# First attention of a two-layer Flamingo block: DMA transposes of the context in place of TensorE transposes and ScalarE copies, and nine of twelve key tiles normalised on ScalarE

## The chip, the cores and the metric

The kernel runs on one core of a Trainium2 chip. The metric is the device time of one execution in microseconds. Three runs of the kernel before took 1739.41 us in the median (1732.79 to 1740.16). The engines are TensorE (PE, with its weight loads as PEld), VectorE (DVE), ScalarE (ACT), GpSimd (POOL) and SyncE (SP), which issues most transfers.

## The reference

A block of two layers over a batch of 32 samples. Each sample has 56 tokens of width 128 (`x`) and 1500 context keys of width 96 (`ctx_768`). Cut to its four steps:

```python
x = x + tanh(g_xattn[0]) * L0_xattn(layernorm(x), ctx)   # one head, width 128, context is layer-normalised
x = x + tanh(g_ffn[0])   * L0_ffn(layernorm(x))          # three dense layers with weights of +1 and -1
x = x + tanh(g_xattn[1]) * L1_xattn(layernorm(x), ctx)   # 16 heads of width 64, context as it is
x = x + tanh(g_ffn[1])   * L1_ffn(layernorm(x))          # mixture of experts, 16 experts, top 4
```

Only the first step matters here:

```python
x1 = layernorm(modality1, ln1_g, ln1_b)
x2 = layernorm(modality2, ln2_g, ln2_b)    # modality2 is the context, 1500 keys
q = x1 @ Wq + bq;  k = x2 @ Wk + bk;  v = x2 @ Wv + bv
attn = softmax(q @ k.T * scaling, axis=-1)
return (attn @ v) @ Wo + bo
```

## The kernel before

The kernel has no planner. Each engine has its own program, written out in order (`block.sync`, `block.gpsimd`, `block.scalar`, `block.vector`, `block.tensor`), and semaphores tie the programs together. The stages follow each other: preparation (weights folded together, two layer norms of `x`), the first attention, the dense layers, the second attention, the mixture of experts.

The first attention folds the weights so that a sample's scores are its context, normalised but neither scaled nor projected, times a matrix `A0` of 97 rows and 56 columns. Row 97 (index `C`) meets a column of ones in the context; into it the kernel writes the negated maximum of each query's scores, so that the exponential needs no shift of its own. One sample is 12 tiles (`J`) of 125 keys (`KP`) by 96 channels. For sample b:

- SP loads the context into `raw[b % 4]` (`load_a`).
- DVE takes the mean and variance of each tile (`stats`, L842, and a chain of small instructions, L849 to L858), POOL raises the variance to the power -0.5 (`rstd_a`, L442).
- The tiles are normalised in place: the first `DJ` = 7 on DVE (L864 and `tensor_scalar`, L867), the other five on ACT (`normalise`, L593).
- ACT casts the sample to bf16 (`nat_hi`, L579), POOL subtracts that from the fp32 value to get an fp16 rest (`nat_lo`, L448). Both have 97 columns a tile, the last one constant.
- PE turns both (`fill_a`, L1247): 24 transposes of 125x97 in four quarters of six, into PSUM banks 4 and 7, and ACT copies each quarter to `T_hi` and `T_lo` (`fill_evac`, L575).
- PE finds the scores' maxima from the high parts alone (`maximum_a`, L1278, three matmuls of 500 columns), DVE reduces them (`maxima_a`, L874, L878), PE turns the result into a row (`shift_a`, L1284), and DVE adds it into `A0_hi` (`row_a`, L884). Only then the scores of sample b may start: PE waits for the semaphore `rowA`.
- PE makes the scores (`scores_a`, L1253 to L1255, 36 matmuls), ACT the exponentials (L608, two halves `exp`), DVE their fp16 rests (L893, `P_lo`), PE the products with the context (`values_a`, L1261 to L1263, 36 matmuls), ACT copies the result to `U0` (L615).

The engines work ahead by different amounts. In its body for sample b, DVE takes the statistics of b + 4, the rests of b, the maxima of b + 1, the row of b + 1 and normalises b + 3. ACT makes the exponentials of b, copies turned quarters of b + 1, normalises and casts b + 2, copies the result of b and the first quarters of b + 2. POOL subtracts for b + 2 and makes the power for b + 4. PE makes the scores of b, turns the low part of b + 1, makes two maxima of b + 1, half of the values of b, the third maximum, the other half, the shift of b + 1, and turns the high part of b + 2. The first and last four samples are written out, those between run in a loop of four bodies (`stage_a_items`).

The second attention already turns its context with DMA transposes (`turn_high`, L360, and `turn_low`, L369), of tiles padded to 128 keys and 128 columns; the pads are set by POOL (L496, L499).

Of the kernel before, what the change touches and what calls it, by code (L numbers as in the profile page):

```python
# [5 lines left out]
def flamingo_two_layer_kernel(nc, a, out):  # L6
# [25 lines left out]
    C1 = C + 1  # L32
# [5 lines left out]
    DJ = 7  # L38
# [26 lines left out]
    NATW = C1 + 1  # L65

    ctx = ExitStack()
    with ctx:
# [27 lines left out]
        work = sb("work", [128, 2 * J * C + 5 * (J * NATW // 2) + 5 * (J * 128 // 2) + QN + QN // 2])  # L96
# [12 lines left out]
        nat_hi = [carve(J * NATW // 2, bf16, KP).rearrange("p (j c) -> p j c", j=J) for _ in range(2)]  # L109
        nat_lo = [carve(J * NATW // 2, fp16, KP).rearrange("p (j c) -> p j c", j=J) for _ in range(2)]  # L110
        T_hi = [carve(J * 64, bf16).rearrange("p (j k) -> p j k", j=J) for _ in range(2)]
        T_lo = [carve(J * 64, fp16).rearrange("p (j k) -> p j k", j=J) for _ in range(2)]
        P = [carve(HQ, rows=KP) for _ in range(4)]
        P_lo = [carve(HQ // 2, fp16, KP) for _ in range(4)]
# [8 lines left out]
        carve = carver(work[:, :], 2 * J * C + 4 * (J * NATW // 2) + 4 * J * 64)  # L123
# [3 lines left out]
        for _ in range(2):  # L127
# [6 lines left out]
        carve = carver(work[:, :], 2 * J * C + 4 * (J * NATW // 2) + 4 * J * 64)  # L134
# [54 lines left out]
        nat_hi += [part(J * NATW // 2, bf16, KP).rearrange("p (j c) -> p j c", j=J) for _ in range(2)]  # L189
        nat_lo += [part(J * NATW // 2, fp16, KP).rearrange("p (j c) -> p j c", j=J) for _ in range(2)]  # L190
# [53 lines left out]
            stA smA rsA shA x2 x2s natA_hi natA_lo fillA fevA maxA redA negA mtA rowA qkA expA ploA pvA uA  # L244
# [73 lines left out]
        def _(eng):  # L318
# [11 lines left out]
            with eng.Fori(1, NB // 4) as i:  # L330
                for k in range(4):
                    load_a(4 * i + k, k)
# [66 lines left out]
        def _(eng):  # L399
# [9 lines left out]
            for k in range(4):  # L409
                eng.memset(nat_hi[k][:, :, C:C1], 1.0).then_inc(s["const"], 1)  # L410
                eng.memset(nat_lo[k][:, :, C:C1], 0.0).then_inc(s["const"], 1)
            for k in range(2):
                eng.memset(T_hi[k], 0.0).then_inc(s["const"], 1)
                eng.memset(T_lo[k], 0.0).then_inc(s["const"], 1)
            eng.memset(mneg0[:, :], 0.0).then_inc(s["const"], 1)
            eng.memset(A0_hi[:, TOK:TOK + 128], 0.0).then_inc(s["const"], 1)
            n += 1 + 1 + 12 + 2
            eng.wait_ge(s["const"], n)
            for t in (idf, idb, idh):
# [6 lines left out]
               .then_inc(s["const"], 1)  # L426

# [16 lines left out]
            def low_part(b, k, hi, lo):  # L444
# [3 lines left out]
                eng.tensor_tensor(nat_lo[k][:, :, 0:C], src, nat_hi[k][:, :, 0:C], ALU.subtract)\  # L448
# [11 lines left out]
            rstd_a(1, 1)  # L460
            low_a(0, 0)
# [86 lines left out]
        def _(eng):  # L548
# [23 lines left out]
            def fill_evac(src_bank, q, k, sig):  # L572
                T, dt = (T_hi, bf16) if q < 2 else (T_lo, fp16)
                src = bank16(src_bank, dt)[0:C1, 0:6 * 128].rearrange("p (j k) -> p j k", j=6)
                eng.activation(T[k][0:C1, 6 * (q % 2):6 * (q % 2) + 6, 0:KP], src[:, :, 0:KP], ACT.Copy)\  # L575
                   .then_inc(sig, 1)

            def high_part(k, sig):
                eng.activation(nat_hi[k][:, :, 0:C], raw[k].rearrange("p (j c) -> p j c", j=J), ACT.Copy)\  # L579
                   .then_inc(sig, 1)  # L580


            def fill_a(b, k, quarters):
                for q in quarters:
                    eng.wait_ge(s["fillA"], 4 * b + q + 1)
                    fill_evac((4, 7)[q % 2], q, k % 2, s["fevA"])
# [16 lines left out]
            def body_a(b, k):  # L603
# [5 lines left out]
                if later(b, 1):  # L609
                    fill_a(b + 1, (k + 1) % 4, (2, 3))  # L610
# [5 lines left out]
                if later(b, 2):  # L616
                    fill_a(b + 2, (k + 2) % 4, (0, 1))
# [4 lines left out]
            fill_a(0, 0, (0, 1, 2, 3))  # L622
            fill_a(1, 1, (0, 1))
# [538 lines left out]
        def _(eng):  # L1162
            eng.wait_ge(s["x_in"], 16)
            eng.wait_ge(s["const"], 27)
# [78 lines left out]
            def fill(dst_bank, q, k, sig):  # L1243
                src, ident, dt = (nat_hi[k], idb, bf16) if q < 2 else (nat_lo[k], idh, fp16)
                dst = bank16(dst_bank, dt)
                for i in range(6):
                    mm = eng.transpose(dst[0:C1, 128 * i:128 * i + KP], src[:, 6 * (q % 2) + i, 0:C1],  # L1247
                                       ident[0:KP, 0:KP])
                mm.then_inc(sig, 1)

# [8 lines left out]
            def values(dst, k, j, slot, c0, width, sig):  # L1259
                hi = P[slot].bitcast(bf16)[:, 2 * c0 + 1:2 * (c0 + width):2]  # L1260
                eng.matmul(dst, nat_hi[k][:, j, 0:C1], hi, start=(j == 0), stop=False)  # L1261
                eng.matmul(dst, nat_lo[k][:, j, 0:C1], hi, start=False, stop=False)
                mm = eng.matmul(dst, nat_hi[k][:, j, 0:C1], P_lo[slot][:, c0:c0 + width], start=False,  # L1263
# [5 lines left out]
            def fill_a(b, k, quarters):  # L1269
                for q in quarters:  # L1270
# [30 lines left out]
            def body_a(b, k):  # L1301
# [15 lines left out]
                if later(b, 2):  # L1317
                    fill_a(b + 2, (k + 2) % 4, (0, 1))
# [303 lines left out]
```

## Time and profile before

| | us |
|---|---|
| median of three runs (lowest, highest) | 1739.41 (1732.79, 1740.16) |
| profiled execution | 1733.94 |
| its span, first to last instruction | 1731.9 |
| first attention, first row L884 to last | 92.5 to 398.3 |
| busy over the span: PE, DVE, ACT, POOL | 1572.8, 1279.0, 854.3, 611.7 |

The span is what the trace shows; the execution's own time has some 2 us around it. A busy time is the union of an engine's instructions, so a busy PE is not PE at its peak, and a DVE instruction that waits for a port counts as busy all the while. In the timelines a start is in us from the span's start, "x5" are five instructions merged into one row with the time from the first start to the last end, and in brackets stands how long the engine had idled and what released it.

### The profile page before, as it was taken

Reading aid. Unit: us, or ns where it says so; the run is one execution under the profiler, and the core shown is the slowest. Engines: PE = TensorE matmul, PEld = TensorE weight load, DVE = VectorE, ACT = ScalarE, POOL = GpSimd, SP = SyncE. Lnnn points to the kernel's source line nnn. Section 1 sums busy time; section 2 is a strip of 40 time slices with the busy share of each in tenths; the row PEclk is TensorE's granted clock in tenths of the full one; section 3 lists DMA queues with packets and bytes.
Section 4 is the critical chain, followed back from the end, with each engine's and each line's share of the span. In section 5 each row is a group of like instructions: output and inputs, shape, how many; then the busy total and the mean of one; then the engine's idle time right before and its main releaser. Section 6 shows DMA issues by size and latency. Waiting matters only on the chain.

```text
span 1731.9 us, 40348 instructions
## 1 busy us (share of the span) xinstructions
PE 1572.8 (91%) x16017; PEld 1082.4 (62%) x16017; DVE 1279.0 (74%) x2697; ACT 854.3 (49%) x1567; POOL 611.7 (35%) x704
## 2 busy tenths in 40 slices
PE   6677777777998999999999999999999999998787
PEld 5556666665464666666666666666666666755333
DVE  4699999994588777777777777777777777613885
ACT  0366667664473455554555545555455554511222
POOL 2344444442062333343333433334343343310233
PEclk9766666668998999999999999999999999998899
DMA  6011111101001212112221222212112121000000
GB/s 174 6 62 57 56 61 55 53 27 47 0 1 32 55 36 59 36 44 54 41 57 33 49 49 39 59 33 49 49 42 56 33 53 31 11 1 1 0 11 11
DMA packets 123299, 70.34 MB, mean 41 GB/s; under 512 B 107596, under 2 KB 114828, under 8 KB 123148
## 3 DMA queue, kind: packets, MB, share of 16 engines
q1 hardware_dynamic: 120400, 65.92, 15.4%
q10 hardware_dynamic: 2748, 2.29, 0.5%
q8 instruction: 109, 1.79, 0.4%
q14 instruction: 42, 0.34, 0.1%
HBM read 42.09 MB, written 0.92 MB: 25 GB/s over the span
## 4 chain that ended last, share of the span: by engine, by line
PE 78%; DVE 13%; issue 5%; ACT 1%; DMA 1%; POOL 1%; ACTq 0%; DVEq 0%; SPq 0%; POOLq 0%
PE ps L1438 9%; PE ps L1440 9%; PE ps L1439 9%; PE ps L1410 8%; PE ps L1456 6%; PE ps L1458 6%; PE ps L1457 6%; PE ps L1502 3%; DVE st L842 2%; DVE mx L987 2%; PE ps L1247 2%; DVE mx L874 2%; PE ps L1227 2%; PE ps L1278 2%; PE ps L1467 1%
## 5 line engine op out<-in xcount | busy, mean ns | idle before, releaser
L987 DVE TENSOR_REDUCE mx<-ps 128x1 f32<-128x500 f32 x672 | 452.2, 675 | 185.1 <-PE ps L1410 184.2
L680 ACT ACTIVATE spare<-ps 125x448 f32<-125x448 f32 x512 | 278.8, 545 | 266.4 <-PE ps L1440 259.4
L482 POOL TENSOR_TENSOR spare<-spare 125x256 f16<-125x256 f32 x256 | 157.1, 614 | 429.2 <-DVE spare L1006 429.2
L1439 PE MATMUL ps<-AU,work 96*128 96x448 bf16 x768 | 271.7, 354 | 0.0
L1440 PE MATMUL ps<-AU,work 97*128 97x448 f16 x768 | 271.4, 353 | 0.0
L1438 PE MATMUL ps<-AU,work 97*128 97x448 bf16 x768 | 271.0, 353 | 0.0
L1410 PE MATMUL ps<-work,AU 96*128 96x500 bf16 x672 | 256.8, 383 | 4.7 <-DVE mx L987 3.2
L1006 DVE TENSOR_TENSOR spare<-spare 125x640 f16<-125x640 f32 x256 | 220.3, 860 | 47.8 <-ACT spare L680 47.8
L1456 PE MATMUL ps<-work,spare 125*128 125x97 bf16 x1792 | 252.1, 207 | 0.0
L1458 PE MATMUL ps<-work,spare 125*128 125x97 bf16 x1792 | 251.7, 207 | 0.0
L680 ACT ACTIVATE work<-ps 125x448 f32<-125x448 f32 x256 | 139.4, 544 | 144.2 <-PE ps L1440 137.9
L1456 PEld LDWEIGHTS ps<-work,spare 125*128 125x128 bf16 x1792 | 175.3, 98 | 23.8
L1458 PEld LDWEIGHTS ps<-work,spare 125*128 125x128 f16 x1792 | 174.8, 98 | 0.0
L482 POOL TENSOR_TENSOR work<-work 125x256 f16<-125x256 f32 x128 | 78.5, 614 | 204.1 <-DVE work L1006 204.1
L1456 PE MATMUL ps<-work 125*128 125x97 bf16 x896 | 126.1, 207 | 0.0
L1458 PE MATMUL ps<-work 125*128 125x97 bf16 x896 | 125.9, 207 | 0.0
L1457 PE MATMUL ps<-Mh_hi,spare 125*128 125x96 f16 x896 | 125.6, 206 | 0.0
L1457 PE MATMUL ps<-Mh_lo,spare 125*128 125x96 f16 x896 | 125.6, 206 | 0.0
L1440 PEld LDWEIGHTS ps<-AU,work 97*128 97x128 bf16 x768 | 75.5, 98 | 72.1 <-issue 0.7
L1439 PEld LDWEIGHTS ps<-AU,work 96*128 96x128 f16 x768 | 74.6, 97 | 66.6 <-issue 0.9
L1006 DVE TENSOR_TENSOR work<-work 125x640 f16<-125x640 f32 x128 | 104.5, 816 | 7.2 <-ACT work L680 7.2
L575 ACT ACTIVATE work<-ps 97x750 f16<-97x750 f16 (+1 forms) x128 | 95.0, 795 | 29.9 <-PE ps L1247 29.6
(264 smaller groups left out, 3656.2 us busy)
## 6 DMA issues: line engine op xcount, KB each, us to landing
work<-in_ctx_dram SPq DMA_DIRECT2D x48, 562.5 KB
AU<-in_ctx_dram SPq DMA_DIRECT2D x16, 562.5 KB
AU<-in_x_dram SPq DMA_DIRECT2D x1, 896.0 KB, 5.7
out_dram<-work SPq DMA_DIRECT2D x4, 224.0 KB, 2.5
AU<-in_L_xattn_Wq_dram ACTq DMA_DIRECT2D x1, 512.0 KB, 6.6
AU<-in_L_xattn_Wo_dram ACTq DMA_DIRECT2D x1, 512.0 KB, 10.3
wg<-in_L_ffn_w_gate_dram SPq DMA_DIRECT2D x1, 512.0 KB, 10.1
wu<-in_L_ffn_w_up_dram SPq DMA_DIRECT2D x1, 512.0 KB, 11.5
```

Source lines behind the costliest of these rows:

```text
L482: eng.tensor_tensor(cP_lo[u % 3][:, QD:QN], cP[u % 3][:, QD:QN], cP[u % 3].bitcast(bf16)[:, 2 * QD + 1:2 * QN:2], ALU.subtract).then_inc(s ...
L575: eng.activation(T[k][0:C1, 6 * (q % 2):6 * (q % 2) + 6, 0:KP], src[:, :, 0:KP], ACT.Copy)\
L680: eng.activation(cP[u % 3][:, HQ * h:HQ * h + HQ], ps[0:KP, (2 * u + h) % 3, 0:HQ], ACT.Exp)\
L987: eng.tensor_reduce(mx[:, t, c:c + 1], ps[:, 5 + m % 2, 0:KC], AX.X, ALU.max).then_inc(s["redC"], 1)
L1006: eng.tensor_tensor(cP_lo[u % 3][:, 0:QD], cP[u % 3][:, 0:QD], cP[u % 3].bitcast(bf16)[:, 1:2 * QD:2], ALU.subtract)\
L1410: eng.matmul(ps[:, 5 + m % 2, 0:KC], AUhi[0:C, b, 128 * t:128 * t + 128], cT_hi[b % 3][0:C, 4 * c:4 * c + 4, 0:KP], start=True, stop=True) ...
L1438: eng.matmul(dst, cT_hi[b % 3][0:C1, j, :], hi, start=True, stop=False)
L1439: eng.matmul(dst, cT_lo[b % 2][0:C, j, :], hi[0:C], start=False, stop=False)
L1440: eng.matmul(dst, cT_hi[b % 3][0:C1, j, :], lo, start=False, stop=True).then_inc(s["qkC"], 1)
L1456: eng.matmul(dst, w, cn_hi[b % 3][0:KP, j, 0:C1], start=first, stop=False, skip_group_check=True)
L1457: eng.matmul(dst[:, 0:C], w, cn_lo[b % 2][0:KP, j, 0:C], start=False, stop=False, skip_group_check=True)
L1458: mm = eng.matmul(dst, cP_lo[u % 3][:, 128 * t:128 * t + 128], cn_hi[b % 3][0:KP, j, 0:C1], start=False, stop=last, skip_group_check=True)
```

## The change

The context tiles get 128 columns and 128 rows like those of the second attention (`NATW` = 128, buffers laid out anew). POOL pads them once: zeros in rows 96 to 127, then ones (high) or zeros (low) in columns 96 to 127, 16 memsets in place of 12 smaller ones; ACT and POOL wait for `padA` before their first cast and subtraction. The transposes on PE and the copies on ACT are gone; SP issues two DMA transposes a sample, `turn_a(b + 2)`, between loads. PE's maxima wait for the high one (`turnHA`) and the scores for the low one (`turnLA`). `DJ` goes from 7 to 3. SP's loop is written out, the loops of the other engines make five turns in place of six, and the last eight samples are written out.

```diff
-    DJ = 7
+    DJ = 3
-    NATW = C1 + 1
+    NATW = 128
-            with eng.Fori(1, NB // 4 - 1) as i:
+            with eng.Fori(1, NB // 4 - 2) as i:
...
-            for b in range(NB - 4, NB):
+            for b in range(NB - 8, NB):
...
+            def turn_a(b, k):
+                eng.wait_ge(s["natA_hi"], b + 1)
+                wait(eng, s["turnHA"], 16 * b)
+                wait(eng, s["qkA"], 2 * b - 2)
+                eng.dma_start_transpose(T_hi[k % 2], nat_hi[k].rearrange("p j c -> p (j c)")).then_inc(s["turnHA"], 16)
+                eng.wait_ge(s["natA_lo"], b + 1)
+                wait(eng, s["turnLA"], 16 * b)
+                eng.dma_start_transpose(T_lo[k % 2], nat_lo[k].rearrange("p j c -> p (j c)")).then_inc(s["turnLA"], 16)
+            def body_a(b, k):
+                if later(b, 5):
+                    load_a(b + 5, (k + 1) % 4)
+                if later(b, 2):
+                    turn_a(b + 2, (k + 2) % 4)
...
+            eng.wait_ge(s["const"], 15)
+            for k in range(4):
+                eng.memset(nat_hi[k][96:128, :, :], 0.0).then_inc(s["padA"], 1)
+                eng.memset(nat_lo[k][96:128, :, :], 0.0).then_inc(s["padA"], 1)
+            eng.wait_ge(s["padA"], 8)
+            for k in range(4):
+                eng.memset(nat_hi[k][:, :, C:128], 1.0).then_inc(s["padA"], 1)
+                eng.memset(nat_lo[k][:, :, C:128], 0.0).then_inc(s["padA"], 1)
...
             def body_a(b, k):
...
-                if later(b, 1):
-                    fill_a(b + 1, (k + 1) % 4, (2, 3))
                 if later(b, 2):
                     normalise(b + 2, (k + 2) % 4)
                     high_a(b + 2, (k + 2) % 4)
                 eng.wait_ge(s["pvA"], b + 1)
                 eng.activation(U0[0:C1, bass.ds(b * S, S)], ps[0:C1, 3, 0:S], ACT.Copy).then_inc(s["uA"], 1)
-                if later(b, 2):
-                    fill_a(b + 2, (k + 2) % 4, (0, 1))
...
             def maximum_a(b, k, c):
-                eng.wait_ge(s["fevA"], 4 * b + (1 if c == 0 else 2))
+                if c == 0:
+                    eng.wait_ge(s["turnHA"], 16 * b + 16)
...
                 eng.wait_ge(s["rowA"], b + 1)
-                eng.wait_ge(s["fevA"], 4 * b + 4)
+                eng.wait_ge(s["turnLA"], 16 * b + 16)
```

Line numbers in the orders of the changed kernel are its own. On SP, at the start of the first attention, the kernel before issues loads alone, in a loop of four; its last two and the end of the loop:

```order
L327 ISA [waits s_natA_lo]
L327 DMA AU<-in_ctx_dram 125x1152
L327 ISA [waits s_natA_lo]
L327 DMA AU<-in_ctx_dram 125x1152
L330 REGISTER_ALU
L330 COMPARE_AND_BRANCH
```

The changed kernel, from the first transposes to those of the third sample (L334 the high part, L337 the low one, L328 a load):

```order
L334 DMA_TRANSPOSE work<-work 128x12x128 [waits s_natA_hi]
L337 DMA_TRANSPOSE work<-work 128x12x128 [waits s_natA_lo]
L328 DMA work<-in_ctx_dram 125x1152 [waits s_natA_lo]
L334 DMA_TRANSPOSE work<-work 128x12x128 [waits s_turnHA,s_natA_hi]
L337 DMA_TRANSPOSE work<-work 128x12x128 [waits s_turnLA,s_natA_lo]
L328 DMA work<-in_ctx_dram 125x1152 [waits s_natA_lo]
L334 DMA_TRANSPOSE work<-AU 128x12x128 [waits s_qkA,s_turnHA,s_natA_hi]
L337 DMA_TRANSPOSE work<-AU 128x12x128 [waits s_turnLA,s_natA_lo]
```

Each load now stands behind a low transpose, each high transpose behind a load.

On ACT, the body of the first sample before, from its exponentials (L608) to those of the next (`work` and `AU` hold the context buffers, `ps` is PSUM):

```order
L608 ACTIVATE work<-ps 125x336 x2
L575 ACTIVATE work<-ps 97x6x125 x2
L593 ACTIVATE AU<-AU 125x96 x5
L579 ACTIVATE AU<-AU 125x12x96
L615 ACTIVATE AU<-ps 97x56
L575 ACTIVATE work<-ps 97x6x125 x2
L608 ACTIVATE work<-ps 125x336 x2
```

The same body in the changed kernel:

```order
L618 ACTIVATE work<-ps 125x336 x2
L603 ACTIVATE AU<-AU 125x96 x9
L594 ACTIVATE AU<-AU 125x12x96
L623 ACTIVATE AU<-ps 97x56
L618 ACTIVATE work<-ps 125x336 x2
```

The copies of the turned quarters are gone on both sides of the normalisation, which has nine instructions in place of five.

On PE, between the last scores of the second sample (L1255) and its first values (L1261 to L1263), before:

```order
L1255 MATMUL ps<-AU,work 128x56
L1247 MATMUL ps<-idh,AU 97x125 x12
L1278 MATMUL ps<-work,AU 128x500 x2
L1261 MATMUL ps<-work 97x56
L1262 MATMUL ps<-work 97x56
L1263 MATMUL ps<-work 97x56
```

And in the changed kernel (L1252 the last scores, L1270 the maxima):

```order
L1252 MATMUL ps<-AU,work 128x56
L1270 MATMUL ps<-work,AU 128x500 x2
L1258 MATMUL ps<-work 97x56
L1259 MATMUL ps<-work 97x56
L1260 MATMUL ps<-work 97x56
```

The maxima follow the scores directly.

## Rows read from the trace of the kernel before

**Rows 1.** The page: its span, and busy time, share and instructions of each engine.

```profile
span 1731.9 us, 40348 instructions
...
PE 1572.8 (91%) x16017; PEld 1082.4 (62%) x16017; DVE 1279.0 (74%) x2697; ACT 854.3 (49%) x1567; POOL 611.7 (35%) x704
```

**Rows 2.** Windows, first attention: busy us (instructions) by engine, clock, DMA share, GB/s.

```profile
260.00:303.00 43.00, 33.06 (x429) 28.17 (x428) 39.98 (x143) 30.11 (x58) 18.18 (x8) 0.68 0.15 55
```

**Rows 3.** Line L884: instructions, ns shortest/median/longest, first and last start, forms.

```profile
L884 DVE TENSOR_TENSOR AU<-ps,AU x32: 178/180/180, 92.5 to 398.3; 1x56 bf16 x24, 1x56 bf16<-1x56 bf16 x8
```

**Rows 4.** Timeline, DVE, end of the stage: start, duration in us, engine, line, operation.

```profile
377.54 0.18 DVE L884 TENSOR_TENSOR AU<-ps,AU 1x56 bf16 x1
```

**Rows 5.** Timeline, DVE, one sample in the loop.

```profile
244.04 0.18 DVE L884 TENSOR_TENSOR AU<-ps,AU 1x56 bf16 x1
...
244.34 1.76 DVE L867 TENSOR_SCALAR work<-work,AU 125x96 f32<-125x96 f32 x7
246.02 1.05 DVE L842 BATCH_NORM_STATS2 st<-AU 125x6 f32<-125x96 f32 x6
246.99 0.91 DVE L893 TENSOR_TENSOR work<-work 125x336 f16<-125x336 f32 x2
247.82 0.57 DVE L842 BATCH_NORM_STATS2 st<-AU 125x6 f32<-125x96 f32 x3
248.31 1.24 DVE L874 TENSOR_REDUCE mx<-ps 56x1 f32<-56x500 f32 x2
250.25 0.67 DVE L874 TENSOR_REDUCE mx<-ps 56x1 f32<-56x500 f32 x1 [0.70 <-PE ps L1278]
...
251.81 2.27 DVE L851 TENSOR_TENSOR AU<-st 125x12 f32<-125x12 f32 x1
...
254.68 0.18 DVE L884 TENSOR_TENSOR AU<-ps,AU 1x56 bf16 x1
```

**Rows 6.** Timeline, ACT, the same sample.

```profile
246.48 0.45 ACT L608 ACTIVATE work<-ps 125x336 f32<-125x336 f32 x1 [0.39 <-PE ps L1255]
247.15 1.48 ACT L575 ACTIVATE work<-ps 97x750 f16<-97x750 f16 x2 [0.21 <-PE ps L1247]
248.51 1.89 ACT L593 ACTIVATE work<-work,AU 125x96 f32<-125x96 f32 x5
250.50 1.16 ACT L579 ACTIVATE work<-work 125x1152 bf16<-125x1152 f32 x1
```

**Rows 7.** Timeline, POOL, the same sample.

```profile
251.74 2.31 POOL L448 TENSOR_TENSOR work<-work 125x1152 f16<-125x1152 f32 x1 [5.38 <-ACT work L579]
```

**Rows 8.** Timeline, PE, the same sample: transposes, maxima, first values, third maximum.

```profile
246.26 1.48 PE L1247 MATMUL ps<-idh,work 125*97 125x125 f16 x12
247.53 1.04 PE L1278 MATMUL ps<-work,AU 97*128 97x500 bf16 x2
248.37 0.25 PE L1261 MATMUL ps<-work,AU 125*97 125x56 bf16 x1
249.84 0.38 PE L1278 MATMUL ps<-work,AU 97*128 97x500 bf16 x1
```

**Rows 9.** Timeline, DVE, an earlier sample.

```profile
102.20 2.05 DVE L864 SCALAR_TENSOR_TENSOR AU<-AU 125x12 f32<-125x12 f32 x1
```

**Rows 10.** Line L360, the high transposes of the second attention on SP's queue.

```profile
L360 SPq DMA_TRANSPOSE work<-work x32: 1414/1433/2457, 409.7 to 1447.9; - x32
...
DMA to landing us min/median/max: 3.6/3.7/4.8
```

**Rows 11.** Timeline, DVE, the first sample's maxima.

```profile
89.85 1.25 DVE L874 TENSOR_REDUCE mx<-ps 56x1 f32<-56x500 f32 x2
```

**Rows 12.** Timeline, ACT, the first sample's normalisation.

```profile
77.25 1.90 ACT L593 ACTIVATE work<-work,AU 125x96 f32<-125x96 f32 x5 [6.53 <-DVE AU L864]
```

**Rows 13.** Timeline, POOL, preparation.

```profile
43.99 3.96 POOL L432 TENSOR_TENSOR rstd<-rstd,nhalf 112x4 f32<-112x4 f32 x4 [34.38 <-DVE rstd L817]
```

**Rows 14.** Timeline, POOL, pads of the second attention.

```profile
402.52 4.01 POOL L496 MEMSET work<- 32x1536 bf16 x3 [7.78 <-ACT AU L615]
```

More of the change, by code:

```diff
@@ L108, in flamingo_two_layer_kernel @@
         raw = [carve(J * C, rows=KP) for _ in range(2)]
-        nat_hi = [carve(J * NATW // 2, bf16, KP).rearrange("p (j c) -> p j c", j=J) for _ in range(2)]
-        nat_lo = [carve(J * NATW // 2, fp16, KP).rearrange("p (j c) -> p j c", j=J) for _ in range(2)]
+        nat_hi = [carve(J * 64, bf16).rearrange("p (j c) -> p j c", j=J) for _ in range(2)]
+        nat_lo = [carve(J * 64, fp16).rearrange("p (j c) -> p j c", j=J) for _ in range(2)]
         T_hi = [carve(J * 64, bf16).rearrange("p (j k) -> p j k", j=J) for _ in range(2)]
         T_lo = [carve(J * 64, fp16).rearrange("p (j k) -> p j k", j=J) for _ in range(2)]
-        P = [carve(HQ, rows=KP) for _ in range(4)]
-        P_lo = [carve(HQ // 2, fp16, KP) for _ in range(4)]
+        P = [carve(PW, rows=KP) for _ in range(4)]
+        P_lo = [carve(PW // 2, fp16, KP) for _ in range(4)]
         carve = carver(work[:, :], 2 * J * C)
@@ L132, in flamingo_two_layer_kernel @@
         rc = carve(QT)
-        carve = carver(work[:, :], 2 * J * C + 4 * (J * NATW // 2) + 4 * J * 64)
+        carve = carver(work[:, :], 2 * J * C + 7 * J * 64 + 48)
         xh2 = carve(TOK // 2, bf16)
@@ L188, in flamingo_two_layer_kernel @@
         raw += [part(J * C, rows=KP) for _ in range(2)]
-        nat_hi += [part(J * NATW // 2, bf16, KP).rearrange("p (j c) -> p j c", j=J) for _ in range(2)]
-        nat_lo += [part(J * NATW // 2, fp16, KP).rearrange("p (j c) -> p j c", j=J) for _ in range(2)]
+        nat_hi += [part(J * 64, bf16).rearrange("p (j c) -> p j c", j=J) for _ in range(2)]
+        nat_lo += [part(J * 64, fp16).rearrange("p (j c) -> p j c", j=J) for _ in range(2)]
         sm = [part(6 * J, rows=KP).rearrange("p (n j) -> p n j", n=6) for _ in range(2)]
@@ L327, in load_a @@
                 eng.dma_start(raw[k], ctx_v[b]).then_inc(s_rawA[k], 16)
+            def turn_a(b, k):
[11 more added lines that the diff above has]
+                    turn_a(b + 2, (k + 2) % 4)
             for b in range(4):
                 load_a(b, b)
-            with eng.Fori(1, NB // 4) as i:
-                for k in range(4):
-                    load_a(4 * i + k, k)
+            turn_a(0, 0)
+            load_a(4, 0)
+            turn_a(1, 1)
+            for b in range(NB):
+                body_a(b, b % 4)
             def rows_of(t, span, n):
@@ L408, in _ @@
             eng.memset(spread[:, :], 0.0).then_inc(s["const"], 1)
[L409 to L414, printed above, removed]
             eng.memset(mneg0[:, :], 0.0).then_inc(s["const"], 1)
             eng.memset(A0_hi[:, TOK:TOK + 128], 0.0).then_inc(s["const"], 1)
-            n += 1 + 1 + 12 + 2
+            n += 1 + 1 + 2
             eng.wait_ge(s["const"], n)
@@ L460, in _ @@
             rstd_a(1, 1)
+            eng.wait_ge(s["padA"], 16)
             low_a(0, 0)
@@ L569, in _, with high_part @@
                 eng.activation(A0_hi[0:C1, cols_of(g)], ps[0:C1, g, 0:GT], ACT.Copy).then_inc(s["a0hi"], 1)
[L572 to L575, printed above, removed]
+            def high_part(k, sig):
+                eng.activation(nat_hi[k][0:KP, :, 0:C], raw[k].rearrange("p (j c) -> p j c", j=J), ACT.Copy)\
                    .then_inc(sig, 1)
[L578 to L586, printed above, removed]
             def normalise(b, k):
@@ L1240, in _ @@
                    .then_inc(s["a0"], 1)
[L1243 to L1249, printed above, removed]
             def scores(dst, T, j, hi, lo, sig):
```

31 lines of the change are left out of this document (10 added, 21 removed).

## The prediction

> **What bounds the kernel now.** I first read the page: PE is busy 91% of the span and DVE 74% [rows 1], a mean over unlike stages. So I asked for the busy time of the first attention, the only stage that the change touches besides the preparation, by a window: there DVE is busy 39.98 of 43.00 us, PE 33.06, ACT 30.11, POOL 18.18, TensorE is granted 0.68, between its two levels of 1.2 and 2.4 GHz, and the DMA engines are 0.15 busy [rows 2]. A sample's beat is told by L884, the DVE instruction that writes the row of maxima without which PE can't start the sample's scores ("the row" from here on): 32 of them, the first at 92.5, the last at 398.3 [rows 3], and the 29th, the last one of the steady part, at 377.54 [rows 4]. That makes (377.54 - 92.5) / 28 = 10.18 us a sample, and 20.8 us for the last three.
>
> One sample in order of time shows the loop [rows 5 to 8]; I count from the row at 244.04. Scores fill PE until 246.26 (+2.22), then come twelve transposes, and only at 247.53 (+3.49) the first maximum matmul. The third maximum starts on DVE at 250.25, 2.72 later, after 0.70 of idling for PE. Behind it, DVE works through three statistics and the small chain L849 to L858 before the next row, and there L851 takes 2.27 us, where as small an instruction as L884 takes 0.18 [rows 3]: POOL's subtraction L448 (2.31) has started at 251.74. The next row is at 254.68. So the stage has two coupled limits: PE's order from row to third maximum, and a DVE that must pass the small chain before POOL blocks it or wait for POOL's end.
>
> **Which DVE instructions are blocked.** All 32 L884 took 178 to 180 ns [rows 3], whatever POOL did; L864, the next instruction, took 2.05 us at 102.20 [rows 9]. L884 has one operand in PSUM, L849 to L864 have theirs in SBUF. So I let a row pass and block L849 to L867. In the Trainium skill, SBUF — State Buffer, "Who interferes with whom", DVE and GpSimd share one port pair, whoever starts first holds it for the whole instruction, and a DVE instruction with at most one SBUF input outside the two-port modes doesn't contend; the trace agrees, with 180 ns at most for L884. If the row were blocked too, the first of the two samples below would cost 9.99 us in place of 7.43.
>
> **The change, part by part.** Of a sample PE loses 24 transposes, ACT four PSUM copies and DVE four of seven L867; ACT gains four L593, SP two DMA transposes.
>
> DVE: 7 L867 take 1.68 us from their start to the next instruction's, 0.24 each [rows 5], so DVE loses 0.96.
>
> DMA: the second attention runs the same transpose (12 tiles, 128x12x128), 3.6 / 3.7 / 4.8 us from issue to landing [rows 10]. I take 3.7. The lower bound is the 1.4 us that the issue alone takes there; the upper is 9.6 (one transpose behind another, each at the longest 4.8), since in the second attention they come tens of us apart and here three transfers fall into 9 us. I take the value of the nearest row and keep the rest for the rivals. The Trainium skill, VectorE: DVE Perf Modes, "The three transpose paths", gives the DMA path 1309 ns for one 128x128 bf16 tile against TensorE's 390 ns and advises TensorE. Twelve tiles one after another would by that be an estimated 15.7 us, and the stage would run at some 14 us a sample; the row of 3.7 us for twelve speaks against it.
>
> ACT: from the second exponential's start (246.48, +2.44) the evacuations (247.15) go, so the first L593 starts at +2.77 (an instruction starts about 0.1 before the row of the one ahead ends). Five L593 take 1.99 to the cast L579 [rows 6], nine 1.99 + 4 x 0.37 = 3.47. The cast then starts at +6.24, and POOL's L448 1.24 later, as from 250.50 to 251.74 [rows 6, 7]: it blocks DVE from +7.48 to +9.79.
>
> *First sample* (DVE not blocked at its start). The first maximum moves from +3.49 to +2.22, by PE the third is on DVE at 2.22 + 2.72 = +4.94 [rows 8]. DVE by itself: the second P_lo waits for the second exponential, +2.94; 0.42, three statistics 0.49, two maxima 1.24 [rows 5]: the third maximum at +5.09, which is the later. L851 starts 1.56 behind it (250.25 to 251.81), and from it to the row it is 0.18 + 0.60 (254.68 less L851's end at 254.08): the row is at 5.09 + 1.56 + 0.78 = **+7.43**. The chain's last instruction starts 0.2 before that, 0.26 before POOL's block. L864 behind the row is caught and waits to +9.79.
>
> *Second sample* (from its own row). L864 goes on at 9.79 - 7.43 = +2.36; three L867 end at 3.17, six statistics (0.97) 4.14, two P_lo (0.83) 4.97, three statistics 5.46, two maxima 6.70. PE's values wait for the first P_lo (4.56) and would give the third maximum at 4.62 + 1.47 + 0.41 = 6.50 [rows 8], so it is DVE's 6.70. L849, 1.37 later at +8.07, stands inside the block (+7.48 to +9.79): the row is at 9.79 + 0.19 + 0.78 = **+10.76**. The next sample is like the first.
>
> The transpose of the high part is issued at +7.46 of the sample before and lands 3.7 later at +11.2, that is +3.7 in a second sample and +0.4 in a first one. In the second PE waits 1.5 us with its maxima, 2.22 to 3.7, but the values behind them wait for P_lo anyway (3.7 + 2 x 0.42 = 4.56). What is queued behind the wait on PE costs nothing while that holds. The low part's transpose has until the next scores: issued at about +9.9, landed at +13.6 against a row at 18. On SP a sample's load now stands behind the low transpose ahead of it, both freed by the same subtraction.
>
> Pair: 7.43 + 10.76 = 18.19, **9.1 a sample**, 1.09 less (10.18 - 9.09); 28 x 1.09 = **-30.5 us**.
>
> Start: the first row comes 2.63 after the first maximum (89.85 to 92.5) [rows 11]. Now the first L593 at 77.25 [rows 12] + 3.47 + 1.16 for the cast + 0.1 gives the issue at 82.0, landing 85.7, first maximum on DVE 0.64 later at 86.35, row at 89.0: **-3.5 us**.
>
> End: without statistics the last three rows take 20.8 now. In the new order the first is PE's, 2.22 + 2.72 + 1.2 = 6.1; the second waits for its transpose, +11.2 - 6.1 = +5.1, and lands at 9.0; the third is 6 again: 21.1, **+0.3**.
>
> At nothing: POOL's sixteen pad memsets, the dearer eight 1.34 each [rows 14], at most 21 us; POOL idles 34.38 us before its first power at 43.99 [rows 13], which covers them. Without the cover it would be the few us that they reach past 43.99. Four more samples stand outside the loops, and SP's loop is written out: no row prices that; between -2 and +2, taken as 0.
>
> Sum: -30.5 - 3.5 + 0.3 = **-33.7**. The profiled execution took 1733.94 (span 1731.9, 2.0 around it), so 1700.2; it lies 5.5 below the median 1739.41 and above the lowest of the runs, and I add half of that: **1703 us**.
>
> **The rivals.** (a) *The transposes land late, slower than before.* If a high transpose lands 5.9 us or more after its issue, 7.46 + 5.9 - 10.75 puts the first sample's maxima at +2.6, the small chain meets the block there too, and every sample is a second one: 10.75, +0.57 x 28 = +16; with the start 1.6 earlier and 4 more at the end some +18, **1755**. For it: three transfers in 9 us where there was one load, on the queue of one engine. Against it: 4.8 at the longest of 32 [rows 10], and DMA engines that are 0.15 busy now [rows 2]. Any other delay of that size in cast, issue or landing does the same. 12%. The figure of the page on transposes would be this rival with a landing of 15.7, (7.46 + 15.7 + 2.72 + 2.34) / 2 = 14.1 a sample and some 1840 us; after the row of 3.7 I give it 1 of the 12.
>
> (b) *The block catches the chain in every sample.* The lead is only 0.26 us. If L858 is caught, the row is at 9.79 + 0.2 = 10.0, and 28 x 0.18 = 5 is all that the steady part gives: **1728**. For it: in the sample shown the block starts 0.07 before L851, in the middle of the chain. Against it: both chains, ACT's to the block and DVE's to L858, hang on the same second exponential, so PE's speed doesn't move the lead. 12%.
>
> (c) *It goes better.* DVE's own work in the sample shown is 10.64 - 0.70 idle - 2.09 blocked = 7.85, less 0.96 = 6.89; with half a block, 1.15, 8.04 is the floor. My walk has PE at 1.2 GHz throughout (500 columns in 0.42 us), and the granted mean is above that. At 8.4 a sample: 28 x 1.78 = 50, **1683**; at the floor 1673. 15%.
>
> **How the numbers follow.** Forecast 61% (1692 to 1714), (a) 12%, (b) 12%, (c) 15%. The range 1680 to 1730 leaves out (a), the edge of (b) and the best of (c), under 2 in 10. What this kernel's measurement can tell from no change is 0.5%, 8.7 us. Faster: forecast, (c) and 5 of (b)'s 12, 81%; same: the other 7%; slower: (a), 12%.
>
> **What would show it.** In the new profile: the rows in a short and a long step by turns (7.4 and 10.8), 9.1 in the mean; the first at 89; the high transposes at 3.7 from issue to landing; in every second sample DVE's L864 blocked some 2 us, in the other one L849 to L851; PE's maxima right behind the scores. It is wrong if the landing is above 5.9, if every sample has a blocked small chain, or if PE waits for the transposes with its values.

## The result, and the profile after

The changed kernel took 1710.93 us in the median of four runs (1707.71 to 1715.23); the kernel before, on the same chip, 1736.1 (1731.61 to 1740.16). The ratio is 0.9857, 95% interval [0.9817, 0.9897]: 1.4% faster, 8 us above the forecast of 1703 and inside the range.

The page after: span, and busy time of each engine, against [rows 1].

```profile
span 1711.7 us, 38389 instructions
...
PE 1534.8 (90%) x15249; PEld 1045.0 (61%) x15249; DVE 1248.1 (73%) x2569; ACT 807.6 (47%) x1567; POOL 621.8 (36%) x708
```

The window of [rows 2] after, with the same columns (last three: granted clock, DMA share, GB/s):

```profile
260.00:303.00 43.00, 31.41 (x372) 26.47 (x373) 39.67 (x140) 26.93 (x64) 20.94 (x10) 0.50 0.66 147
```

The line of the row instruction after, now L889, against [rows 3]:

```profile
L889 DVE TENSOR_TENSOR AU<-ps,AU x32: 178/180/181, 89.5 to 376.3; 1x56 bf16 x20, 1x56 bf16<-1x56 bf16 x12
```

The span is 20.2 shorter. The clock sits at the lower level, 0.50 or 1.2 GHz, where it was 0.68; the DMA engines are 0.66 busy where they were 0.15. The 29th row stands at 351.24, so the steady part takes (351.24 - 89.53) / 28 = 9.35 us a sample against 10.18.

Three samples in order of time, VectorE after, against [rows 5] and [rows 9] (start, duration, engine, line; in brackets the idle time ahead):

```profile
231.42 0.18 DVE L889 TENSOR_TENSOR AU<-ps,AU 1x56 bf16 x1
231.63 0.17 DVE L869 SCALAR_TENSOR_TENSOR AU<-AU 125x12 f32<-125x12 f32 x1
...
237.43 0.67 DVE L879 TENSOR_REDUCE mx<-ps 56x1 f32<-56x500 f32 x1 [1.03 <-PE ps L1270]
...
238.80 2.36 DVE L854 TENSOR_TENSOR AU<-st 125x12 f32<-125x12 f32 x1
...
241.94 0.18 DVE L889 TENSOR_TENSOR AU<-ps,AU 1x56 bf16 x1
...
248.59 0.18 DVE L854 TENSOR_TENSOR AU<-st 125x12 f32<-125x12 f32 x1
...
249.57 0.18 DVE L889 TENSOR_TENSOR AU<-ps,AU 1x56 bf16 x1
249.78 2.06 DVE L869 SCALAR_TENSOR_TENSOR AU<-AU 125x12 f32<-125x12 f32 x1
...
257.63 1.68 DVE L854 TENSOR_TENSOR AU<-st 125x12 f32<-125x12 f32 x1
...
260.09 0.18 DVE L889 TENSOR_TENSOR AU<-ps,AU 1x56 bf16 x1
```

POOL after, its subtractions L468 in the same stretch, against [rows 7]:

```profile
238.76 2.36 POOL L468 TENSOR_TENSOR work<-work 125x1152 f16<-125x1152 f32 x1 [5.02 <-ACT work L594]
...
249.45 2.37 POOL L468 TENSOR_TENSOR AU<-AU 125x1152 f16<-125x1152 f32 x1 [5.20 <-ACT AU L594]
...
256.91 2.36 POOL L468 TENSOR_TENSOR AU<-AU 125x1152 f16<-125x1152 f32 x1 [2.87 <-ACT AU L594]
```

The middle sample (241.94 to 249.57, 7.63) is the forecast's first one: the small chain starts before the block, and the block then catches L869 behind the row (2.06). The next (10.52) is its second one: L854 is caught at 257.63. The sample ahead of them (231.42 to 241.94, 10.52) was not forecast. Nothing blocks it at its start; its third maximum comes late, after 1.03 of idling for TensorE, and so L854 starts 0.04 behind the block. Over the steady part the order is mostly long, long, short. In the ten short samples the chain's last instruction, L863, starts only 0.03 to 0.11 before the block (here at 249.35, the block at 249.45).

The DMA issues on SP's queue, from its timeline after (L334 a high transpose, L328 a load; the duration is that of the issue alone):

```profile
224.70 0.79 SPq L328 DMA_DIRECT2D AU<-in_ctx_dram  x1
228.20 2.00 SPq L334 DMA_TRANSPOSE work<-work  x1
...
233.51 0.47 SPq L328 DMA_DIRECT2D work<-in_ctx_dram  x1
238.71 1.76 SPq L334 DMA_TRANSPOSE work<-work  x1
...
242.64 0.84 SPq L328 DMA_DIRECT2D work<-in_ctx_dram  x1
249.40 1.42 SPq L334 DMA_TRANSPOSE work<-AU  x1
```

The landings of all L334 after, from their line, against [rows 10]:

```profile
DMA to landing us min/median/max: 3.6/4.3/8.6
```

One by one, the transpose of 228.20, issued 3.5 behind a load, took 6.0 to land; that of 238.71, 5.2 behind one, 4.3; that of 249.40, 6.8 behind one, 3.6. The first of these serves the long sample at 231.42.

### The profile page after: what moved, and what is told of

It is laid out like the page before. It is cut to its first block, busy times and chain, and to the rows that moved or that the text cites. A ratio compares the mean times of both kernels' runs of the same rounds, so it can differ in the third digit from the quotient of the medians.

```text
span 1711.7 us, 38389 instructions
## 1 busy us (share of the span) xinstructions
PE 1534.8 (90%) x15249; PEld 1045.0 (61%) x15249; DVE 1248.1 (73%) x2569; ACT 807.6 (47%) x1567; POOL 621.8 (36%) x708
## 4 chain that ended last, share of the span: by engine, by line
PE 77%; DVE 10%; DMA 5%; ACT 4%; issue 3%; POOL 1%; ACTq 0%; SPq 0%; DVEq 0%; POOLq 0%
PE ps L1424 9%; PE ps L1425 9%; PE ps L1426 9%; PE ps L1396 8%; PE ps L1442 6%; PE ps L1444 6%; PE ps L1443 6%; PE ps L1488 3%; DMA work<-work 2%; DVE mx L992 2%; PE ps L1270 2%; PE ps L1232 2%; PE ps L1453 1%; DMA work<-AU 1%; ACT work L603 1%
## 5 line engine op out<-in xcount | busy, mean ns | idle before, releaser
L1250 PE MATMUL ps<-AU,work 97*128 (+1 forms) x384 | 57.4, 227 | 62.5 <-DVE AU L889 62.5
## 6 DMA issues: line engine op xcount, KB each, us to landing
work<-in_ctx_dram SPq DMA_DIRECT2D x48, 562.5 KB
AU<-in_ctx_dram SPq DMA_DIRECT2D x16, 562.5 KB
```

Of the source, the lines that this page charges most:

```text
L1250: eng.matmul(dst, T_hi[T][0:C1, j, :], hi, start=True, stop=False)
```

## The experiments

Each kernel was timed beside the kernel before on its chip. The steady part is measured as above, first row to 29th row.

| kernel | first, 29th row | us a sample | median us | ratio to before, interval |
|---|---|---|---|---|
| before | 92.48, 377.54 | 10.18 | | |
| after | 89.53, 351.24 | 9.35 | 1710.93 | 0.9857 [0.9817, 0.9897] |
| e1, no loads | 92.03, 343.61 | 8.99 | 1701.57 | 0.9797 [0.9781, 0.9814] |
| e2, short block | 88.03, 335.38 | 8.83 | 1695.61 | 0.9759 [0.9743, 0.9775] |
| e3, transposes alone | 92.29, 345.95 | 9.06 | 1702.76 | 0.9814 [0.9781, 0.9847] |
| e4, three tiles alone | 91.85, 366.46 | 9.81 | 1729.82 | 0.9962 [0.9947, 0.9978] |
| f1, ACT early | 94.35, 327.61 | 8.33 | 1683.72 | 0.9668 [0.9636, 0.9699] |
| f2, f1 unrolled | 95.43, 326.54 | 8.25 | 1684.94 | 0.9692 [0.9657, 0.9727] |
| f3, nine tiles | 92.82, 332.72 | 8.57 | 1692.18 | 0.9727 [0.9700, 0.9754] |
| f4, load on ACT | 91.34, 352.76 | 9.34 | 1719.55 | 0.9886 [0.9858, 0.9915] |
| g1, f1 without loads | 90.57, 316.66 | 8.07 | 1675.57 | 0.9657 [0.9613, 0.9700] |
| g2, before, ACT early | 92.11, 343.78 | 8.99 | 1696.69 | 0.9765 [0.9724, 0.9806] |
| g3, g2 with cast first | 92.42, 318.49 | 8.07 | 1676.16 | 0.9658 [0.9613, 0.9702] |
| g4, f1, low part on PE | 94.65, 343.07 | 8.87 | 1705.25 | 0.9819 [0.9779, 0.9859] |

### e1: no loads

```diff
-                if later(b, 5):
-                    load_a(b + 5, (k + 1) % 4)
...
-            load_a(4, 0)
```

The statistics, which waited for the load, now wait for the subtraction of the sample that had the buffer before.

> The changed kernel without the context loads after the first four samples (each buffer is normalised again, so the work on it stays, but the output is not the reference's). Theory A: a high transpose that is issued while the load ahead of it on SP's queue is still under way lands 2 us later, and that makes a third, needless long sample. Without loads all high transposes then land in 3.6 to 4.0 us, the samples go by turns short and long (7.5 and 10.5) as I had forecast, 9.0 to 9.1 a sample in place of 9.35, and the kernel is 7 to 10 us faster than the changed one (about 1702). Rival B: the transposes are slow because two of them a sample fill the DMA engines, or for what the other engines do: landings stay at 4.3 in the median with 6 and more at the longest, and the time is that of the changed kernel within 3 us.

The rows alternate, mostly 7.4 and 10.5. VectorE of e1, two samples:

```profile
207.63 0.18 DVE L889 TENSOR_TENSOR AU<-ps,AU 1x56 bf16 x1
207.84 2.06 DVE L869 SCALAR_TENSOR_TENSOR AU<-AU 125x12 f32<-125x12 f32 x1
...
215.68 1.69 DVE L854 TENSOR_TENSOR AU<-st 125x12 f32<-125x12 f32 x1
...
218.15 0.18 DVE L889 TENSOR_TENSOR AU<-ps,AU 1x56 bf16 x1
...
224.63 0.18 DVE L854 TENSOR_TENSOR AU<-st 125x12 f32<-125x12 f32 x1
...
225.58 0.18 DVE L889 TENSOR_TENSOR AU<-ps,AU 1x56 bf16 x1
```

The third long sample is gone, and the high transposes land in 3.6 in the median. So the load makes them late, and the late ones make the third sample.

### e2: a short block

```diff
-                eng.tensor_tensor(nat_lo[k][0:KP, :, 0:C], src, nat_hi[k][0:KP, :, 0:C], ALU.subtract)\
+                eng.tensor_tensor(nat_lo[k][0:KP, 0:1, 0:C], src[:, 0:1, :], nat_hi[k][0:KP, 0:1, 0:C], ALU.subtract)\
```

> The changed kernel with POOL's subtraction cut to one of the twelve tiles (the other eleven low parts are left zero, so the output is a little off). Theory A has POOL's block of DVE as what separates a long sample (10.5) from a short one (7.5): with a block of some 0.3 us in place of 2.36 no chain is caught for long, and the samples are bound by the path from cast over transpose to the maxima, 7.5 to 8.3 each, so the steady part takes 28 to 50 us less and the kernel 1660 to 1685. Rival C: the long samples come from PE at 1.2 GHz and the wait for the transposes, the block being only where DVE happens to stand: 9 us a sample or more, less than 10 us gained.

Behind the first sample (11.0) none takes more than 9.6, so the block makes the long ones; but the time missed the expected 1660 to 1685. In the loop samples take 8.4 to 9.5, because now every cast comes soon enough behind a load: the high transposes land in 4.5 in the median. TensorE's waits in e2, 180 to 300 (total, times, longest):

```profile
PE ps L1271 <- DMA work<-work: 7.4, 7, 1.3
PE ps L1271 <- DMA work<-AU: 6.8, 7, 1.2
```

That is 1.0 a sample for a high transpose. The expectation had the path over the transpose as the bound, but not that a load would slow it in every sample.

### e3 and e4: one part of the change alone

```diff
-    DJ = 3
+    DJ = 7
```

> The changed kernel with seven key tiles on DVE again and five on ScalarE: the DMA transposes alone. By my walk ScalarE's cast ends 1.4 us earlier after the row, so POOL blocks DVE from about +6.0 to +8.3, DVE comes to its small chain later (+6.9) and is caught in every sample: a row every 9.2 to 9.4 us, none short, the kernel within 5 us of the changed one: the move of four tiles to ScalarE buys nearly nothing and all the gain is the transposes'. Rival D: DVE's relief is the gain and the transposes give only the time on ScalarE: 10 us a sample and 1728 or more.

e4 is the kernel before with the opposite edit.

> The kernel before with three tiles on DVE and nine on ScalarE, TensorE transposes and ScalarE copies kept: the other half of the change alone. ScalarE then has two exponentials, four copies, nine tiles, the cast and the result, some 8.7 us a sample plus its waits, and the cast comes 1.4 us later: by theory A 10.0 to 10.5 a sample, the time of the kernel before within 8 us, perhaps slower. Rival D: some 9.3 a sample, 20 us or more faster than before.

The transposes alone give all of the gain and perhaps more: e3's steady part is shorter by 0.29 a sample and its last three rows take 20.9 in place of 25.1. The two intervals overlap, so the times alone don't prove e3 faster than the changed kernel; they show no gain from the four tiles either. In e3 the cast comes four normalisations earlier, and in every sample of the steady part the block holds up L854, which takes 1.2 to 1.5 in the loop (VectorE of e3):

```profile
262.82 1.23 DVE L854 TENSOR_TENSOR AU<-st 125x12 f32<-125x12 f32 x1
...
264.84 0.18 DVE L889 TENSOR_TENSOR AU<-ps,AU 1x56 bf16 x1
265.05 0.17 DVE L869 SCALAR_TENSOR_TENSOR AU<-AU 125x12 f32<-125x12 f32 x1
```

A sample of 9.06 is a little less than the 9.2 to 9.4 expected.

Without the transposes, as in e4, three tiles on VectorE gain 0.4%; a sample takes 9.81, between the 10.0 to 10.5 expected and rival D's 9.3. The later cast moves the block past the small chain, onto VectorE's next normalisations. But the chain then waits 0.76 a sample for ScalarE's nine (15.2 over 20 samples from 100 to 300), and TensorE's transposes of the high part, which wait for the cast too, now stand behind the row: in the loop the scores start 1.0 to 1.6 behind it, where it was 0.5.

### f1 and f3: moving the block

f1 is e3 with ScalarE's five normalisations ahead of the exponentials:

```diff
             def body_a(b, k):
+                if later(b, 2):
+                    normalise(b + 2, (k + 2) % 4)
                 for u in range(2):
...
                 if later(b, 2):
-                    normalise(b + 2, (k + 2) % 4)
                     high_a(b + 2, (k + 2) % 4)
```

> The changed kernel with seven tiles on VectorE (as e3), and ScalarE's five normalisations put before the sample's exponentials in place of behind them (the statistics they need are ready at the row). In e3 ScalarE idles 3 us between the row and the first exponential; so the cast starts at about +3.4 from the row in place of +4.7, POOL's subtraction runs from about +4.5 to +6.9, in place of +5.9 to +8.3, beside three statistics, the three maxima (an operand in PSUM) and three more statistics, none of which it blocked so far. Theory (where the block falls decides): no L854 to L863 is blocked, 7.7 to 8.0 us a sample in place of 9.06, some 1670 us. Rival 1 (the exponentials come 0.95 later, and with them the second P_lo, the values and the third maximum): 8.5 to 9.0, 1687 to 1700. Rival 2 (statistics are blocked too): 9.0 and more, 1702 or slower.

f3 only sets `DJ = 9` in the changed kernel.

> The changed kernel with nine tiles on VectorE and three on ScalarE. The cast comes 6 x 0.37 = 2.2 us earlier than with three on VectorE, so POOL's subtraction runs from about +5.3 to +7.6. If where the block falls decides, it catches only the end of the small chain, every sample alike: 8.5 to 8.7 us a sample, some 1690 us, faster than e3 (9.06) although VectorE has 0.5 more work a sample. If VectorE's or ScalarE's work decides: VectorE 7.85 + 0.48 of its own plus a whole block of 2.3, 10.3 a sample, 1737; slower than e3 in any case.

f3 took the time that was expected, 8.57 a sample, but by luck: the block doesn't catch the end of its small chain, it ends about where the chain starts. POOL and VectorE of f3:

```profile
260.75 2.37 POOL L468 TENSOR_TENSOR work<-work 125x1152 f16<-125x1152 f32 x1 [2.79 <-ACT work L594]
```

```profile
263.12 0.18 DVE L854 TENSOR_TENSOR AU<-st 125x12 f32<-125x12 f32 x1
```

Nothing of the chain is held up from the first row on, and the sample is VectorE's own work, 8.3, and 0.21 of idling for the third maximum. In f1 no instruction of the small chain is blocked from the first row on either. VectorE of f1:

```profile
257.11 1.24 DVE L880 TENSOR_REDUCE mx<-ps 56x1 f32<-56x500 f32 x2
258.57 0.67 DVE L880 TENSOR_REDUCE mx<-ps 56x1 f32<-56x500 f32 x1 [0.23 <-PE ps L1271]
...
259.35 0.56 DVE L848 BATCH_NORM_STATS2 st<-AU 125x6 f32<-125x96 f32 x3
259.95 0.18 DVE L855 TENSOR_TENSOR AU<-st 125x12 f32<-125x12 f32 x1
```

And POOL of f1:

```profile
256.96 2.37 POOL L468 TENSOR_TENSOR work<-work 125x1152 f16<-125x1152 f32 x1 [1.80 <-ACT work L594]
```

The subtraction ends at 259.33. Beside it the three maxima and the end of three statistics ran in their usual times, and L848 and L855 behind it start free. The mechanism held, but 8.33 a sample and 1683.72 us are short of the 7.7 to 8.0 and 1670. Most samples take 8.0 to 8.3, five 8.7 to 9.5. The window of f1 from 100 to 300:

```profile
100.00:300.00 200.00, 158.33 (x1836) 130.06 (x1835) 184.11 (x817) 92.52 (x216) 111.85 (x49) 0.50 1.02 164
```

By this measure the DMA engines are as good as full (a share of 1.02; f2 shows 0.94 at 166 GB/s), and the high transposes land in 6.7 in the median. g1 below asks what that costs.

### f2: no loops

```diff
-            for b in range(4):
-                body(b, b)
-            with eng.Fori(1, NB // 4 - 2) as i:
-                for k in range(4):
-                    body(4 * i + k, k)
-            for b in range(NB - 8, NB):
+            for b in range(NB):
                 body(b, b % 4)
```

> f1 with all 32 samples of the first attention written out on every engine, no loop. In the loops the first scores matmul starts 0.50 us behind the row, in the written-out samples 0.24. If PE's order from row to third maximum is the bound of f1, 0.26 x 20 = 5 us less than f1; if VectorE is the bound (idle 0.2 a sample in e3), 0 to 2 less. Fetching four times the instructions could cost something: up to +3.

8.25 against 8.33 a sample, and no difference between the times. The earlier scores gain nothing: with VectorE as the beat, TensorE's values wait for P_lo instead.

### f4: the load on another queue

```diff
-                if later(b, 5):
-                    load_a(b + 5, (k + 1) % 4)
...
+                if later(b, 5):
+                    eng.wait_ge(s["natA_lo"], b + 2)
+                    eng.dma_start(raw[(k + 1) % 4], ctx_v[b + 5]).then_inc(s_rawA[(k + 1) % 4], 16)
                 if later(b, 2):
                     normalise(b + 2, (k + 2) % 4)
```

> The changed kernel (three tiles on VectorE), with the load of sample b + 5 issued on ScalarE's queue behind the second exponential, not on SP's between the transposes. Theory A1 (a transpose waits in its queue for the load ahead of it): the high transposes land 3.6 to 3.9 us after their issue in all samples, rows by turns short and long; the issue costs ScalarE some 0.3 to 0.8 us, which moves cast and block as much, so 9.1 to 9.5 a sample, 1703 to 1715. Theory A2 (load and transpose share the DMA engines, whatever the queue): landings of 4.3 to 6 us stay, since load and transpose still overlap, and a third long sample or long samples only, 9.4 to 10.5, 1712 to 1745.

Not faster than the changed kernel: 1719.55 lies in A2's range. A low transpose in the chain of waits of f4 (start, us to landing):

```profile
241.28 9.85 DMA work<-work
```

The load's issue on ScalarE's queue, from the timeline of f4:

```profile
241.54 0.27 ACTq L619 DMA_DIRECT2D work<-in_ctx_dram  x1
```

The transpose was issued 0.26 before the load, on a queue of its own, and took 9.85 to land instead of 3.7. So a load slows a transpose beside it whatever the queue (A2). The high ones landed in 4.4 in the median, 8.2 at the longest. The third long sample, though, is gone, as A1 had it: the rows go by turns, in the loop mostly 10.9 and 7.4, and 9.34 a sample lies in A1's range. This low transpose lands 1.3 behind the row at 249.79, and there the scores wait for it.

### g1: f1 without loads

The edit is e1's, on f1.

> f1 without the context loads after the first four (every later sample computes on what its buffer then holds, so the output is not the reference's). In f1 the DMA engines are 0.97 busy over the steady part and PE's maxima wait 0.43 a sample for their transposes, which land 6.6 us after the issue. Theory (the transfers are f1's bound: load and two transposes together some 8.1 us a sample): without loads the high transposes land in 3.6 to 4.3, that wait goes, and VectorE's own 7.85 is the beat: 7.7 to 7.95 a sample, 1668 to 1675 us. Rival (a loop's late start and PE's order are the bound, transfers only fill the time): 8.05 to 8.3, 1678 to 1685.

The high transposes land in 3.6 in the median, TensorE no longer waits for them, and the samples of more than 8.2 are gone. So the transfers cost f1 0.26 a sample (8.33 - 8.07), some 7 us, by the traces; the times, taken on different chips, don't differ beyond their intervals. The theory's beat was missed, and 8.07 lies where the rival had it: the rows come every 8.03 in the loops, as VectorE, 7.83 busy, idles 0.20 for TensorE's third maximum at 1.2 GHz. VectorE of g1:

```profile
259.90 0.18 DVE L890 TENSOR_TENSOR AU<-ps,AU 1x56 bf16 x1
...
265.60 0.67 DVE L880 TENSOR_REDUCE mx<-ps 56x1 f32<-56x500 f32 x1 [0.20 <-PE ps L1271]
...
267.93 0.18 DVE L890 TENSOR_TENSOR AU<-ps,AU 1x56 bf16 x1
```

### g2 and g3: the kernel before, ScalarE's order alone

g2 is the kernel before with f1's edit; g3 also casts before it copies the low quarters:

```diff
+                if later(b, 2):
+                    normalise(b + 2, (k + 2) % 4)
                 for u in range(2):
...
-                if later(b, 1):
-                    fill_a(b + 1, (k + 1) % 4, (2, 3))
                 if later(b, 2):
-                    normalise(b + 2, (k + 2) % 4)
                     high_a(b + 2, (k + 2) % 4)
+                if later(b, 1):
+                    fill_a(b + 1, (k + 1) % 4, (2, 3))
```

> The kernel before, with TensorE's transposes and seven tiles on VectorE, and only ScalarE's five normalisations put before the exponentials. The cast then starts at about +4.6 from the row in place of +6.5, POOL's subtraction runs from +5.9 to +8.2, and the small chain, from +7.8, loses 0.5 in place of 2.1. Theory (where the block falls decides, also without the DMA transposes): 9.0 to 9.3 a sample in place of 10.18, some 1708 to 1714. Rival (the TensorE transposes are the bound, as the change takes for granted): 9.9 to 10.2, 1732 to 1740.

> g2 with ScalarE's cast also ahead of its copies of the low quarters, so the subtraction runs from about +4.5 to +6.8 and the small chain from +7.8 is not blocked. Theory: the row follows PE's order alone, 6.21 + 1.56 + 0.78 = 8.55 a sample, 28 x 1.63 = 46 less than before, some 1692: nearly f1, with no DMA transpose. Rival (the low quarters, copied later, hold up TensorE's transposes of the next sample): 9.0 to 9.5, 1705 to 1720.

g2 took 8.99 a sample, at the edge of its expectation, but 1696.69 us, under the 1708 expected. g3 is the fastest kernel here that leaves nothing out, level with f1, 3.4% faster than before and clearly ahead of the changed kernel (0.9702 at most against 0.9817 at least), with no DMA transpose in this stage. POOL of g3:

```profile
251.22 2.28 POOL L448 TENSOR_TENSOR work<-work 125x1152 f16<-125x1152 f32 x1 [2.08 <-ACT work L579]
```

VectorE of g3, the sample around it:

```profile
246.83 0.18 DVE L885 TENSOR_TENSOR AU<-ps,AU 1x56 bf16 x1
...
251.12 1.82 DVE L875 TENSOR_REDUCE mx<-ps 56x1 f32<-56x500 f32 x3
...
253.05 0.56 DVE L843 BATCH_NORM_STATS2 st<-AU 125x6 f32<-125x96 f32 x3
253.65 0.18 DVE L850 TENSOR_TENSOR AU<-st 125x12 f32<-125x12 f32 x1
...
254.61 0.18 DVE L885 TENSOR_TENSOR AU<-ps,AU 1x56 bf16 x1
```

The block ends at 253.50, the chain starts at 253.65, and VectorE idles nowhere from row to row, 7.78. That is less than the 8.55 expected, since TensorE ran faster in this sample; in every third one, 8.3, its transposes take as long as in [rows 8]. The window of g3 from 100 to 300:

```profile
100.00:300.00 200.00, 158.71 (x2512) 133.85 (x2510) 191.69 (x853) 165.30 (x328) 114.72 (x51) 0.86 0.20 73
```

At the clock that was granted here, the transposes that the change removed fit beside VectorE's work.

### g4: low parts on TensorE

```diff
-                eng.dma_start_transpose(T_lo[k % 2], nat_lo[k].rearrange("p j c -> p (j c)")).then_inc(s["turnLA"], 16)
...
+                if later(b, 2):
+                    low_back(b + 2, (k + 2) % 4)
...
                 if later(b, 1):
                     shift_a(b + 1)
+                if later(b, 2):
+                    low_turn(b + 2, (k + 2) % 4)
```

`low_turn` are the twelve transposes on TensorE, `low_back` the two copies on ScalarE, behind the copy of the result.

> f1 with the low parts turned by TensorE (twelve transposes behind the shift) and two ScalarE copies, the high parts by DMA as in f1: one DMA transpose a sample in place of two. The wait of PE's maxima for their transposes (0.43 a sample in f1) goes, but twelve transposes (1.48 in the kernel before) stand in 1.07 of idling before the scores. If TensorE's clock stays at 1.2 GHz: 8.0 to 8.6 a sample, 1676 to 1692, no clear gain over f1. If the clock rises, as in the kernel before (0.68 with these transposes): down to VectorE's 7.85, some 1670.

1705.25, slower than f1 and above the expected 1676 to 1692. The share of the DMA engines falls to 0.43, but ScalarE's two copies (255.39 to 256.90, behind the row at 255.20) delay its normalisations: they start 1.58 behind the row, 0.42 in f1. Everything behind them shifts. VectorE's wait in g4, 100 to 300 (total, times, longest):

```profile
DVE work L906 <- ACT work L623: 19.7, 23, 3.3
```

That is 0.86 a sample for the exponentials. My expectation had looked at TensorE alone.

## Why the prediction came out as it did

By its own steps, in spans:

| step | forecast | measured |
|---|---|---|
| steady part, 28 samples | -30.5 | -23.4 |
| start, first row | -3.5 | -3.0 |
| last three rows | +0.3 | +4.3 |
| behind the last row | 0 | +1.8 |
| sum | -33.7 | -20.2 |

In spans the miss is 13.5. That the medians show only 8 is partly luck: the profiled execution of the changed kernel (1713.4) lies above its median, that of the kernel before (1733.94) below its own.

*Which instructions are blocked*: right. All L889 took 178 to 181 ns; L854 and L869 were held up to the block's end.

*First and second sample*: right in kind, 7.63 and 10.52 for 7.43 and 10.76. The 0.20 of the first are TensorE's: the third maximum came at +5.28 in place of VectorE's +5.09. The walk took TensorE's part (2.72) from a sample whose third maximum ran at a granted clock of 0.99 (249.8 to 251.0 of the kernel before), in 0.38 [rows 8]. At 0.50 it takes 0.60:

```profile
236.79 0.60 PE L1270 MATMUL ps<-work,AU 97*128 97x500 bf16 x1
```

That also took most of the lead over the block, 0.10 for the 0.26 forecast. Rival (b) had said that "PE's speed doesn't move the lead"; it does as soon as the third maximum is TensorE's.

*DMA*: the step that failed, as a size. "I take 3.7 ... I take the value of the nearest row": those transposes stood alone, these follow a load that the change itself put ahead of them. Where a short sample was due, landings of 3.6 to 5.2 gave it; at 5.4 to 6.1 the maxima start late, the third maximum with them, and the block catches the chain: rival (a)'s mechanism. (In the mildest of them, 9.80 long, only L863 is caught, at 267.64 for 2.21, as rival (b) had it.) The rival had about the threshold (5.9; with so small a lead it lies between 5.2 and 5.4), but asked for it in every sample. It held in one of three, and e1 shows that the load is its cause: without it the pair stands, 8.99 for the 9.09 forecast.

*End*: I let one of the last three rows wait for its transpose; two did. The sequence did not stand where the strict turn of short and long would have put it. The rows are 9.63, 6.61 and 8.84 apart.

*ACT, nine tiles*: its duration was right (the nine start 3.41 before the cast, 3.47 forecast), its worth not. I booked 0.96 for VectorE and the later cast in one walk and never priced the two halves of the change apart. e3 shows no gain from the relief.

*Rival (c)*: its hope for the clock was wrong in sign. Granted was 0.68 before and 0.50 after; what the change removed was work of TensorE. "My walk has PE at 1.2 GHz throughout" was not so either, as said above for its third maximum.

*What bounds the kernel*: half right. The block was the bound, and where it falls decided in e2, e3, f1, f3, g2 and g3. But I took TensorE's transposes for the other coupled limit; g3 keeps them all and is as fast as f1. What stays open is the clock, 0.50 in f1 and 0.86 in g3: that TensorE's transposes keep it up fits every trace here, but no run changed TensorE's work alone.

## What to carry to other kernels

Where one engine's long instruction holds up another's short ones, first find out which instructions it doesn't hold up, and move it there: here a few lines of ScalarE's order gave 3.4%, the transposes on the DMA engines alone 1.9% (e3), and the whole change 1.4%. A landing time from a quiet stage is a lower bound in a stage that also loads; price a transfer behind the transfers that the change itself puts beside it. Price the parts of a change apart, since one part may pay for the other.

## What the runs showed of the hardware

- Twelve tiles (128x12x128, 2 bytes an element) land 3.6 us after the issue on quiet DMA engines. In the steady part of the changed kernel, behind a load of 562.5 KB issued 3.4 to 3.7 us ahead on the same queue, they took 5.2 to 6.1; in f4 one beside a load on another queue took 9.9.
- Two such transposes and one load each 8.3 us bring the 16 DMA engines to a share of 0.94 to 1.02 (f2, f1), though they move only 164 to 166 GB/s.
- POOL's subtraction (2.3 us) held up VectorE's instructions with two operands in SBUF (L854 2.36, L869 2.06) and, in e4, L867, a TENSOR_SCALAR of one tile and two columns of scalars (three took 2.78 at 141.12, 0.80 elsewhere), and neither maxima out of PSUM nor BATCH_NORM_STATS2 (in g3 three in 0.56, beside it as elsewhere). POOL's power of 125x12 takes as long by the profile, whose spans on POOL are rough, 2.26, and held up nothing: in g3 one starts at 246.87, and L865, with two operands in SBUF, takes 0.17 at 247.04.
- The Trainium skill, SBUF — State Buffer, "Who interferes with whom", says that a VectorE instruction with two SBUF inputs contends with a GpSimd instruction that reads SBUF, and one with at most one, outside the two-port modes, does not. The subtraction agrees for L854 and L869; no run here shows in which mode L867 ran. The power, which reads SBUF too, does not agree, and there the trace decides.
- From 260 to 303 TensorE's granted clock was 0.50 in every kernel with two DMA transposes a sample, 0.60 with twelve TensorE transposes (g4), and 0.58 to 0.90 with all 24 (before, e4, g2, g3).
